# Rolling the middle four turns of an unrolled chunk pipeline into a hardware loop, and reordering the first loads of a language-model tower

## Chip, cores and metric

The kernel runs on one core of a Trainium2 chip. The metric is the device time of one execution in microseconds, as the median of several runs. The trace is one execution recorded by the hardware profiler; its span reaches from the first to the last instruction.

## What is computed

4096 tokens (16 sequences of 256) go through one block of a small language model, all in float32, with D = 256. Cut to its core:

```python
h = w0[x] @ w1 * (x != 0) * 16                       # gather of 512-wide rows, then 512 -> 256
# attention part on layernorm(h): RWKV time mixing, then channel mixing
k, v, r = mix_k(h) @ wk, mix_v(h) @ wv, sigmoid(mix_r(h) @ wr)
x = x + (r * wkv_scan(k, v)) @ wo                    # scan along the 256 tokens of a sequence
x = x + sigmoid(mix(h) @ cwr) * (square(relu(mix(h) @ cwk)) @ cwv)      # 256 -> 1024 -> 256
h = h + x
# feed-forward part on layernorm(h): both operands quantised to FP4 in blocks of 16
h = h + q(silu(q(x) @ q(w_gate).T) * (q(x) @ q(w_up).T)) @ q(w_down).T   # 256 -> 704 -> 256
```

## The kernel before

The tokens are cut into eight chunks of 512 (two sequences, four tiles of 128 tokens). Each chunk goes through three stages: **a** (gather, embedding, normalisation, k/v/r, scan), **b** (output projection, channel mixing) and **c** (quantised feed-forward). Names of steps begin with their stage; steps with **w** run once and quantise, transpose and split the feed-forward weights on the chip. The five engines run at the same time, each through its own list in `ORDER`: a list of (step, lag) pairs. `walk` goes through turns t; in turn t an engine does, in its list's order, each step for chunk t - lag. With lags from -1 to 2 there are eleven turns, t = -1 to 9, and turns 2 to 7 have every chunk step in them. Before, `walk` is an ordinary Python loop, so all eleven turns are written out in the program, and every semaphore wait has a constant as its target.

Order between engines is kept by hand with semaphores that count up through the whole program. `signal(...)` makes 33 of them; SyncE (SP) first adds a start value to each. `ch.times(n, plus)` works out the count that a wait for chunk `ch` needs, and `Signal.count` and `at` use it. Each engine works its list strictly in order, so a wait holds everything behind it on that engine.

At the start, SP issues the loads: token ids, `w1`, then (behind the 33 start values) `wk`, `wv`, `wr` (into `kvr_s`), `w_gate` and `w_up` (into `kkT` by another name), `w_down` (into `hqT`), `cwk`, `wo`, `cwr`, `cwv`. ScalarE (ACT) issues the eleven per-channel parameter vectors (`par`, 128x2 elements each). GpSimd (POOL) gathers embedding rows, two tiles at a time into two buffers (L424); the second pair is gathered once TensorE has transposed the first (turn_a, L488). TensorE (PE) then multiplies by `w1` (emb, L500), ACT writes `h0`, VectorE (DVE) takes its statistics (`a_stat`, L904), POOL makes the coefficients (L432 to L454), ACT normalises (L708), PE transposes (L510), ACT and DVE mix (L731, L918), PE projects (L528).

DVE's list in turn -1 is `w_quant0`, `a_stat`; in turn 0 it begins with `w_quant1`, `a_mix`. `w_quant0` stands behind the parameters on DVE (`rest`, L1150) and needs `w_gate`. PE waits for `wk`, `wv`, `wr` only in front of the first k projection:

```python
if w == 0:
    pe.wait_ge(s_kvr, 48)
```

Of the kernel before, what the change touches and what calls it, by code (L numbers as in the profile page):

```python
# [34 lines left out]
P = 128  # L35
# [8 lines left out]
GP = 88  # L44
# [46 lines left out]
class Chunk:  # L91

    def __init__(self, base):
        self.base, self.parity = base, base % UNROLL

    def times(self, n, plus=0):
        return self.base * n + plus

    def back(self, n):  # L100
        return Chunk(self.base - n)

    def exists(self):
        return 0 <= self.base < CHUNKS

class Signal:
# [8 lines left out]
        return ch.times(self.per, AHEAD * self.per + n)  # L116

def walk(name, steps):

    lags = [lag for order in ORDER.values() for _, lag in order]
    for t in range(min(lags), CHUNKS + max(lags)):
        for step, lag in ORDER[name]:
            ch = Chunk(t - lag)
            if ch.exists() and not (step[0] == "w" and ch.base > 0):
                steps[step](ch)

class Jobs:
# [50 lines left out]
def build(nc, x, tok_w0, tok_w1, params, wk, wv, wr, wo, cwk, cwv, cwr, w_gate, w_up, w_down, out):  # L180
    out_tiles = out.rearrange("s (u p) d -> p (s u) d", p=P)

    with ExitStack() as ctx:
# [6 lines left out]
        def sem(name):  # L190
            return ctx.enter_context(nc.semaphore(name))
# [178 lines left out]

        @block.sync
        def _(sp):
            sp.dma_start(ids_i, x.rearrange("s (u p) -> (s u) p", p=P)).then_inc(s_ids, 16)
            sp.dma_start(w1_s[:], tok_w1.rearrange("(k p) d -> p k d", p=P)).then_inc(s_w1, 16)
            for s in signals:
                sp.sem_inc(s.sem, AHEAD * s.per)
            for k, w in enumerate((wk, wv, wr)):
                sp.dma_start(kvr_s[:, k], w.rearrange("(k p) d -> p k d", p=P)).then_inc(s_kvr, 16)
            for k, w in enumerate((w_gate, w_up)):
                sp.dma_start(raw_up[:, k * GJ:(k + 1) * GJ, :], w.rearrange("(j p) d -> p j d", p=GP)).then_inc(s_raw[k], 16)  # L380
            sp.dma_start(raw_down, w_down.rearrange("(h p) n -> p h n", p=P)).then_inc(s_raw[2], 16)
# [11 lines left out]
            walk("sp", {"c_down0": store(0), "c_down1": store(1)})  # L393
            for j in range(2):
                sp.wait_ge(stored[j].sem, 16 * (AHEAD + CHUNKS))

        @block.gpsimd
        def _(pool):
# [11 lines left out]
            def gather(j):  # L410
                def step(ch):
                    s = ch.parity
                    if j == 0:
                        A.wait_full(pool, ch.back(1), "xt3")
                        A.wait_emptied(pool, ch.back(2), "e1")
                        here = bass.ds(ch.times(TILES), TILES)
                        nc.gpsimd.tensor_copy(ids_now[:, s, :], ids_col[:, 0, here]).then_inc(ids_cut.sem, 1)
                        nc.gpsimd.tensor_copy(mask_now[:, s, :], ids_col[:, 1, here]).then_inc(ids_cut.sem, 1)
                        hold(pool, ids_cut, ch, 2)
                    else:  # L420
                        hold(pool, a_full, ch, A.names.index("xt1") + 1)
                    for q in range(2):
                        t = 2 * j + q
                        pool.indirect_dma_start(rows[:, q, :], None, tok_w0,  # L424
                                                bass.IndirectOffsetOnAxis(ap=ids_now[:, s, t:t + 1], axis=0)
                                                ).then_inc(rows_in[q], 16)
                return step

            def coefficients(ch, sc, mv, coef, done=0):
# [43 lines left out]
            walk("pool", {"gather0": gather(0), "gather1": gather(1), "a_coef": coef_a, "b_sum": sum_b, "b_coef": coef_b, "c_coef0": coef_c(0), "c_coef1": coef_c(1)})  # L473

        @block.tensor
        def _(pe):
            pe.wait_ge(s_ident, 3)
            pe.wait_ge(s_idf, 5)
            nc.tensor.transpose(psA[:, 0, 0:NT], ids_f[:, 0, :], ident[0:NT, 0:NT])
            nc.tensor.transpose(psA[:, 0, NT:2 * NT], ids_f[:, 2, :], ident[0:NT, 0:NT]).then_inc(s_idt, 1)  # L480

            def turn_a(j):
                def step(ch):
                    for t in (2 * j, 2 * j + 1):
                        pe.wait_ge(rows_in[t % 2], ch.times(32, 16 * (j + 1)))
                        A.wait_free(pe, ch, f"xt{t}")
                        for k in range(KE):
                            mm = nc.tensor.transpose(psA[:, A.slot(f"xt{t}"), k * P:(k + 1) * P],  # L488
                                                     rows[:, t % 2, k * P:(k + 1) * P], ident[:])
                        mm.then_inc(a_full.sem, 1)  # L490
                return step

            def emb(j):
                def step(ch):
                    A.wait_free(pe, ch, f"e{j}")
                    pe.wait_ge(s_w1, 16)
# [21 lines left out]
            def project(name):  # L518
                w = "kvr".index(name)

                def step(ch):
                    at(pe, a_mixed, ch, 2 * (w + 1))
                    if w == 0:
                        pe.wait_ge(s_kvr, 48)
# [135 lines left out]
            def each(fn, name, n):  # L660
                return {f"{name}{j}": fn(j) for j in range(n)}

            walk("pe", {**each(turn_a, "a_turn", 2), **each(emb, "a_emb", 2), "a_cols": cols_a,
                            **{f"a_{w}": project(w) for w in "kvr"}, **each(out_b, "b_out", 2), "b_cols": cols_b,
                            "b_gate": gate_b, **each(key, "b_key", 4), **each(value, "b_value", 2), **each(cols_c, "c_cols", 2),
                            **each(up, "c_up", TILES), **each(turn_c, "c_turn", TILES), **each(down, "c_down", 2),
# [1 line left out]

        @block.scalar
        def _(act):  # L670
            with nc.allow_non_contiguous_dma(reason="one value per channel"):
                for k, v in enumerate(params):
                    act.dma_start(par[:, k, :], v.rearrange("(h p) -> p h", p=P)).then_inc(s_par, 16)
# [201 lines left out]
            def each(fn, name, n):  # L875
                return {f"{name}{j}": fn(j) for j in range(n)}

            walk("act", {**each(turn_a, "a_turn", 2), **each(emb, "a_emb", 2), "a_norm": norm_a, "a_y": y_a,
                              "a_cols": cols_a, "a_part": part_a, **{f"a_{w}": project(w) for w in "kvr"},
                              "a_wkv1": lambda ch: exponentials(ch, EXPS[0:4]), "a_wkv2": lambda ch: exponentials(ch, EXPS[4:10]),  # L880
                              "a_wkv3": lambda ch: exponentials(ch, EXPS[10:14]), "b_norm": norm_b, "b_cols": cols_b,
# [4 lines left out]
        def _(dve):  # L886
# [265 lines left out]
            def each(fn, name, n):  # L1152
                return {f"{name}{j}": fn(j) for j in range(n)}

            walk("dve", {"a_stat": emb, "a_mix": mix_a, **{f"a_wkv{k}": lambda ch, k=k: wkv_a(ch, k) for k in range(1, 5)},
                              "b_x1": out_b, "b_mix": mix_b, "b_low": low_b, "w_key": key_w, **each(value, "b_value", 2), **each(statistics_c, "c_stat", 2), **each(quant_c, "c_norm", 2),
                              **each(up, "c_up", TILES), **each(quant_up, "c_quant", TILES), **each(down, "c_down", 2), **each(quant_w, "w_quant", 3),
                              **each(split_w, "w_split", 2), **each(split_c, "c_split", 2)})
# [24 lines left out]
```

## Time and profile before

| | |
|---|---|
| median of 3 runs | 807.54 us (807.33 to 812.4) |
| profiled execution | 812.4 us, span 810.5 us, mean granted TensorE clock 0.949 |
| PE / DVE / ACT / POOL busy | 88% / 81% / 58% / 20% of the span |
| period of a full turn in the middle | 88.3 us, once 86.8 us |
| first gather issued, first row transposed | 5.96 us, 14.54 us |

The profiled execution is the slowest of the three shown, 4.9 us above their median. A timeline row gives start, length, engine, source line, operation and what it writes and reads; in brackets the idle time of the engine before it and what ended it. SPq and ACTq are the queues by which SP and ACT issue DMAs. Rows of the kernel before carry the line numbers of the kernel before.

### The profile page before, as it was taken

The page shows a single profiled execution, that of the slowest core. Times are in us where ns is not written, and L with a number is a line of the kernel's source. Part 1 is how long each engine was busy: PE and PEld are TensorE (multiplying, and loading weights), DVE is VectorE, ACT ScalarE, POOL GpSimd, SP SyncE. Part 2 cuts the span into 40 slices and gives each one's busy share as a digit, 9 for nine tenths or more (in the row PEclk, how much of TensorE's full clock was granted, in tenths as well). Part 3 has the DMA queues.
Part 4 walks back from the last instruction along what each step waited for, and adds up shares of the span by engine and source line. Part 5 has one row for each costly group of instructions (what it writes and reads, how often), then busy time and mean ns, then how long its engine had stood idle before and what let it go on. Part 6 is the DMA issues. An engine that isn't in the chain of part 4 may idle for free.

```text
span 810.5 us, 9889 instructions
## 1 busy us (share of the span) xinstructions
PE 712.5 (88%) x3310; PEld 572.7 (71%) x3310; DVE 652.5 (81%) x1131; ACT 473.6 (58%) x834; POOL 163.6 (20%) x244
## 2 busy tenths in 40 slices
PE   2363789899999899999999999989999999699767
PEld 2231666687688777886688768877788668688665
DVE  2988487898799987898789979998789878983875
ACT  1158468567765668477756776566847774562211
POOL 2223140324022401322022402240132001200000
PEclk9866889999999999999999999999999999899979
DMA  8400000001010000000010001000000000000000
GB/s 194 160 26 26 1 27 0 27 1 27 0 40 14 25 2 27 28 1 26 1 52 2 27 0 40 14 27 1 27 27 1 0 1 27 0 1 14 14 0 27
DMA packets 14904, 19.34 MB, mean 24 GB/s; under 512 B 3942, under 2 KB 12294, under 8 KB 14854
## 3 DMA queue, kind: packets, MB, share of 16 engines
q1 hardware_dynamic: 9302, 10.31, 4.2%
q0 software_dynamic: 2560, 8.39, 3.5%
q10 hardware_dynamic: 2992, 0.01, 0.2%
q8 instruction: 27, 0.44, 0.2%
q14 instruction: 23, 0.19, 0.1%
HBM read 14.51 MB, written 4.19 MB: 23 GB/s over the span
## 4 chain that ended last, share of the span: by engine, by line
PE 53%; DVE 22%; issue 8%; POOL 8%; ACT 6%; DMA 2%; POOLq 0%; DVEq 0%; ACTq 0%
PE psB L537 15%; PE psC L632 10%; PE psB L563 9%; PE psA L528 9%; PE psC L605 5%; DVE mix L918 2%; DMA rows<-L_tok_w,ids_now 2%; PE psC L619 2%; DVE top L349 2%; DVE hq L1097 2%; POOL sc_a L451 1%; ACT kT L708 1%; PE psA L510 1%; DVE top L904 1%; DVE magic L360 1%
## 5 line engine op out<-in xcount | busy, mean ns | idle before, releaser
L537 PE MATMUL psB<-cwv_s,kkT 128*128 128x256 f32 x512 | 113.9, 380 | 0.7 <-ACT kkT L815 0.7
L537 PEld LDWEIGHTS psB<-cwv_s,kkT 128*128 128x128 f32 x512 | 96.0, 190 | 18.0 <-ACT kkT L815 5.6
L605 PE MATMUL psC<-up_hi,xq_hi 128*128 128x352 f32 x256 | 90.3, 353 | 13.2 <-DVE xq_lo L1145 13.0
L424 POOL DMA_INDIRECT rows<-L_tok_w,ids_now x32 | 42.4, 1325 | 273.1 <-PE psA L488 261.5
L528 PE MATMUL psA<-mix,kvr_s 128*128 128x512 f32 x192 | 90.7, 618 | 5.8 <-DVE mix L918 3.5
L632 PE MATMUL psC<-downT,hqT 128*128 128x256 f32 (+1 forms) x384 | 94.9, 392 | 0.0
L632 PEld LDWEIGHTS psC<-downT,hqT 128*128 128x128 f32 (+1 forms) x384 | 68.8, 189 | 23.5 <-issue 15.9
L605 PE MATMUL psC<-up_lo,xq_hi 128*128 128x352 f32 x256 | 84.6, 331 | 0.0
L605 PE MATMUL psC<-up_hi,xq_lo 128*128 128x352 f32 x256 | 84.4, 330 | 0.0
L918 DVE SCALAR_TENSOR_TENSOR mix<-hT,rest,mix 128x512 f32<-128x512 f32 x80 | 54.4, 746 | 24.7 <-ACT mix L731 24.7
L528 PEld LDWEIGHTS psA<-mix,kvr_s 128*128 128x128 f32 x192 | 37.0, 198 | 45.2 <-issue 40.8
L605 PEld LDWEIGHTS psC<-up_hi,xq_hi 128*128 128x128 f32 x256 | 50.1, 196 | 16.9 <-DVE xq_lo L1145 15.7
L563 PE MATMUL psB<-key_hi,cwk_hi 128*128 128x512 f32 x128 | 60.6, 474 | 0.4 <-ACT rr L822 0.4
L500 PE MATMUL psA<-w_s,rowsT 128*128 128x256 f32 x256 | 59.8, 388 | 0.4 <-ACT rowsT L686 0.4
L500 PEld LDWEIGHTS psA<-w_s,rowsT 128*128 128x128 f32 x256 | 49.4, 196 | 7.5 <-ACT rowsT L686 0.7
L563 PE MATMUL psB<-key_lo,cwk_hi 128*128 128x512 f32 x128 | 53.5, 418 | 0.0
L563 PE MATMUL psB<-key_hi,cwk_lo 128*128 128x512 f32 x128 | 53.2, 415 | 0.0
L731 ACT ACTIVATE mix<-hT,par 128x512 f32<-128x512 f32 x80 | 50.9, 716 | 1.1
L838 ACT CAST xq_hi<-psC 128x512 fp32r<-128x512 f32 x16 | 9.4, 587 | 70.0 <-PE psC L591 69.9
L605 PEld LDWEIGHTS psC<-up_lo,xq_hi 128*128 128x128 f32 x256 | 50.0, 195 | 0.5
L852 ACT COPY hqT<-psC 128x512 f32<-128x512 f32 x32 | 18.6, 581 | 53.5 <-PE psC L619 53.5
L605 PEld LDWEIGHTS psC<-up_hi,xq_lo 128*128 128x128 f32 x256 | 49.8, 195 | 0.0
(159 smaller groups left out, 1510.0 us busy)
## 6 DMA issues: line engine op xcount, KB each, us to landing
out<-h SPq DMA_DIRECT2D x16, 256.0 KB, 2.1
mix<-L_attn_cwk SPq DMA_DIRECT2D x1, 1024.0 KB, 15.7
cwv_s<-L_attn_cwv SPq DMA_DIRECT2D x1, 1024.0 KB, 15.8
kkT<-L_ffn_w_gate SPq DMA_DIRECT2D x1, 704.0 KB
kkT<-L_ffn_w_up SPq DMA_DIRECT2D x1, 704.0 KB
hqT<-L_ffn_w_down SPq DMA_DIRECT2D x1, 704.0 KB, 17.6
w_s<-L_tok_w SPq DMA_DIRECT2D x1, 512.0 KB, 4.1
rows<-L_tok_w,ids_now POOLq DMA_INDIRECT x32, 4.4
```

The costliest lines, as they stand in the source:

```text
L349: op = nc.vector.tensor_reduce(big, blocks(data, nb), AX_X, ALU.max, apply_absolute_value=True)
L424: pool.indirect_dma_start(rows[:, q, :], None, tok_w0, bass.IndirectOffsetOnAxis(ap=ids_now[:, s, t:t + 1], axis=0)).then_inc(rows_in[q], 16)
L500: mm = nc.tensor.matmul(psA[:, A.slot(f"e{j}"), q * D:(q + 1) * D], rowsT[:, q, k, :], w1_s[:, k, :], start=(k == 0), stop=(k == KE - 1))
L528: mm = nc.tensor.matmul(psA[:, A.slot(f"{name}{d}")], kvr_s[:, w, k, d * P:(d + 1) * P], mix[:, w, k].rearrange("p c t -> p (c t)"), start ...
L537: mm = nc.tensor.matmul(psB[:, B.slot(name), q * D:(q + 1) * D], lhsT[:, k, (2 * j + q) * P:(2 * j + q + 1) * P], weight[:, k, :], start=( ...
L563: mm = nc.tensor.matmul(psB[:, B.slot(f"kk{m}")], a[:, k, m * P:(m + 1) * P], b[:, k], start=(k == 0 and p == 0), stop=(k == H - 1 and p = ...
L605: mm = nc.tensor.matmul(psC[:, C.slot(name), f, 0:INTER // 2], a[:, k, t * P:(t + 1) * P], b[:, w, k, f * (INTER // 2):(f + 1) * (INTER // ...
L619: mm = nc.tensor.transpose(psC[0:n, C.slot(name), k // 4, (k % 4) * P:(k % 4 + 1) * P], hq[:, t, k * P:k * P + n], ident[:])
L632: mm = nc.tensor.matmul(psC[:, C.slot(name), 0, q * D:(q + 1) * D], hqT[0:n, q, k, :], downT[0:n, k, :], start=(k == 0), stop=(k == KI - 1))
L731: nc.scalar.activation(dst[:, w, d], src[:, d, :, 1:ROW], ACT.Identity, scale=col(m, d)).then_inc(sig.sem, 1)
L852: nc.scalar.copy(dst[:, 0:4, :], ps[:, slot, 0].rearrange("p (k n) -> p k n", k=4))
L918: nc.vector.scalar_tensor_tensor(out=dst[:, w, d], in0=src[:, d, :, 0:T], scalar=rest[:, PARAMS.index(m) - MIXES, d:d + 1], in1=dst[:, w, ...
```

## The change

Four things are changed.

`walk` now writes out turns -1 to 1, then opens a hardware loop (`Fori`) of 2 iterations whose body holds two turns (2 and 3, then 4 and 5), and writes out turns 6 to 9. Inside the body a chunk's number is a register value, so wait targets are register values too, and SP's stores have an address taken from a register.

SP sets the 33 start values before any load, issues the eleven parameter vectors itself, between `w_gate` and `w_up`, and issues `wk`, `wv`, `wr` behind `w_down`.

PE waits for `w1` and for `wk`, `wv`, `wr` once, before its first turn. The two gather semaphores are one, and PE waits for both tiles of a pair before it transposes the first.

```diff
     def times(self, n, plus=0):
-        return self.base * n + plus
+        v = self.base * n + plus
+        return v if self.i is None else self.i * (UNROLL * n) + v
...
+    looped = (CHUNKS + min(lags) - max(lags)) // UNROLL
...
+    for t in range(min(lags), max(lags)):
+        iteration(None, t)
+    with engine.Fori(0, looped) as i:
+        for t in range(max(lags), max(lags) + UNROLL):
+            iteration(i, t)
+    for t in range(max(lags) + UNROLL * looped, CHUNKS + max(lags)):
+        iteration(None, t)
...
-        rows_in = [sem(f"rows_in{q}") for q in range(2)]
+        rows_in = sem("rows_in")
...
+            for s in signals:
+                sp.sem_inc(s.sem, AHEAD * s.per)
             sp.dma_start(ids_i, ...)
             sp.dma_start(w1_s[:], ...)
-            for s in signals:
-                sp.sem_inc(s.sem, AHEAD * s.per)
+            sp.dma_start(raw_up[:, 0:GJ, :], w_gate...)
+            for k, v in enumerate(params):
+                sp.dma_start(par[:, k, :], ...)
+            sp.dma_start(raw_up[:, GJ:2 * GJ, :], w_up...)
+            sp.dma_start(raw_down, w_down...)
             for k, w in enumerate((wk, wv, wr)):
                 sp.dma_start(kvr_s[:, k], ...)
-            for k, w in enumerate((w_gate, w_up)):
-                sp.dma_start(raw_up[:, k * GJ:(k + 1) * GJ, :], ...)
-            sp.dma_start(raw_down, ...)
...
             # tensor
+            pe.wait_ge(s_w1, 16)
+            pe.wait_ge(s_kvr, 48)
...
+                    pe.wait_ge(rows_in, ch.times(16 * TILES, 32 * (j + 1)))
                     for t in (2 * j, 2 * j + 1):
-                        pe.wait_ge(rows_in[t % 2], ch.times(32, 16 * (j + 1)))
```

On SP, at the start of the program, the loads stand like this in the kernel before (`hq` is the buffer of the token ids, `w1_s` that of `w1`):

```order
L373 DMA hq<-x 32x128
L374 DMA w1_s<-L0_tok_w1 128x4x256
L378 DMA kvr_s<-L0_attn_wk 128x2x256
L378 DMA kvr_s<-L0_attn_wv 128x2x256
L378 DMA kvr_s<-L0_attn_wr 128x2x256
L380 DMA kkT<-L0_ffn_w_gate 88x8x256
L380 DMA kkT<-L0_ffn_w_up 88x8x256
L381 DMA hqT<-L0_ffn_w_down 128x2x704
```

and like this in the changed one, with nine more parameter rows at the dots:

```order
L387 DMA hq<-x 32x128
L388 DMA w1_s<-L0_tok_w1 128x4x256
L389 DMA kkT<-L0_ffn_w_gate 88x8x256
L392 DMA par<-L0_attn_ln1_g 128x2x1
...
L392 DMA par<-L0_attn_cm_mix_r 128x2x1
L393 DMA kkT<-L0_ffn_w_up 88x8x256
L394 DMA hqT<-L0_ffn_w_down 128x2x704
L396 DMA kvr_s<-L0_attn_wk 128x2x256
L396 DMA kvr_s<-L0_attn_wv 128x2x256
L396 DMA kvr_s<-L0_attn_wr 128x2x256
```

The k/v/r weights moved from third place to behind the three feed-forward weights and the parameters.

On PE, the first transposes of gathered rows, in the kernel before:

```order
L488 MATMUL psA<-ident,rows 128x128 [waits a_act,rows_in0]
L488 MATMUL psA<-ident,rows 128x128 x3
L488 MATMUL psA<-ident,rows 128x128 [waits a_act,rows_in1]
L488 MATMUL psA<-ident,rows 128x128 x3
L500 MATMUL psA<-w_s,rowsT 128x256 [waits a_act,s_w1]
```

and in the changed one:

```order
L505 MATMUL psA<-ident,rows 128x128 [waits rows_in,a_act,s_kvr,s_w1]
L505 MATMUL psA<-ident,rows 128x128 x3
L505 MATMUL psA<-ident,rows 128x128 [waits a_act]
L505 MATMUL psA<-ident,rows 128x128 x3
L516 MATMUL psA<-w_s,rowsT 128x256 [waits a_act]
```

The very first transpose now stands behind both gathers, `w1` and the k/v/r weights.

On DVE, the entry of the loop in the changed kernel, where the first quantisation of a body begins:

```order
L134 UNCONDITIONAL_BRANCH
L134 ISA
L338 ISA [waits c_dve]
L361 TENSOR_REDUCE top<-hq 128x44 [waits quant]
L359 REGISTER_ALU
L363 TENSOR_SCALAR top<-top 128x44 [waits quant]
L359 REGISTER_ALU
L365 RECIPROCAL top<-top 128x44 [waits quant]
```

A register operation now stands between each two steps, where before there was none. The program's own lists give, per loop body of two turns, 232 register operations on DVE, 134 on ACT, 99 on PE and 38 on POOL. The body holds 560 instructions on DVE and 385 on ACT.

## Rows read from the trace of the kernel before

**Rows 1.** The page: span, and busy time of PE and DVE.

```profile
span 810.5 us, 9889 instructions
...
PE 712.5 (88%) x3310; PEld 572.7 (71%) x3310; DVE 652.5 (81%) x1131; ACT 473.6 (58%) x834; POOL 163.6 (20%) x244
```

**Rows 2.** Busy time in two full turns; columns: stretch, length, engines' busy us, clock, DMA.

```profile
274.95:363.27 88.32, 85.68 (x410) 69.50 (x409) 75.52 (x134) 58.47 (x104) 19.86 (x29) 0.98 0.06 19
...
451.57:538.34 86.77, 84.12 (x410) 68.23 (x409) 75.54 (x134) 58.45 (x104) 19.86 (x29) 1.00 0.07 19
```

**Rows 3.** Waits in 274.95 to 363.27: us in total, times, longest.

```profile
DVE mix L918 <- ACT mix L731: 2.9, 1, 2.9
...
PE psA L510 <- ACT kT L708: 1.9, 1, 1.9
...
PE psC L605 <- DVE xq_lo L1145: 0.7, 1, 0.7
```

**Rows 4.** Timeline of the first 20 us: SP's and ACT's DMA issues.

```profile
0.73 0.39 SPq L373 DMA_DIRECT2D hq<-x  x1
1.18 0.41 SPq L374 DMA_DIRECT2D w_s<-L_tok_w  x1
3.58 0.37 SPq L378 DMA_DIRECT2D kvr_s<-L_attn_wk  x1
...
5.88 0.49 ACTq L673 DMA_DIRECT2D par<-L_attn_cm_mix_r  x1
6.02 5.76 SPq L381 DMA_DIRECT2D hqT<-L_ffn_w_down  x1
```

**Rows 5.** DMA issues with size and median us from issue to landing.

```profile
hqT<-L_ffn_w_down SPq DMA_DIRECT2D x1, 704.0 KB, 17.6
...
hq<-x SPq DMA_DIRECT2D x1, 16.0 KB, 1.9
```

**Rows 6.** Timeline of the first 50 us, the rows from the first gather to the first mix.

```profile
15.92 1.11 PE L488 MATMUL psA<-ident,rows 128*128 128x128 f32 x4 [0.26 <-DMA rows<-L_tok_w,ids_now]
16.57 0.20 ACT L676 ACTIVATE decay<-par 128x2 f32<-128x2 f32 x1 [8.88 <-DMA par<-L_attn_cm_mix_r]
17.09 2.34 DVE L349 TENSOR_REDUCE hq<-kkT 88x64 f32<-88x1024 f32 x2
19.09 0.95 POOL L424 DMA_INDIRECT rows<-L_tok_w,ids_now  x1 [0.30 <-issue]
26.92 0.66 PE L488 MATMUL psA<-ident,rows 128*128 128x128 f32 x4 [0.83 <-DMA rows<-L_tok_w,ids_now]
29.61 2.35 DVE L366 TENSOR_TENSOR kkT<-kkT,hq 88x1024 f32<-88x1024 f32 x2
31.13 0.84 ACT L699 ACTIVATE h<-psA,mask_now 128x256 f32<-128x256 f32 x2 [2.93 <-PE psA L500]
32.00 1.41 DVE L904 BATCH_NORM_STATS2 top<-h 128x6 f32<-128x256 f32 x4
48.40 4.05 DVE L918 SCALAR_TENSOR_TENSOR mix<-hT,rest,mix 128x512 f32<-128x512 f32 x6
```

**Rows 7.** The first 35 us in stretches of 2.5 us; the last number is GB/s.

```profile
7.50:10.00 2.50, 0.00 (x0) 0.00 (x0) 0.00 (x0) 0.19 (x1) 0.94 (x1) 1.00 0.98 272
10.00:12.50 2.50, 0.00 (x0) 0.00 (x0) 0.00 (x0) 0.00 (x0) 0.00 (x0) 1.00 0.90 193
...
17.50:20.00 2.50, 2.50 (x6) 2.05 (x7) 2.50 (x5) 0.24 (x1) 1.85 (x2) 1.00 1.08 221
```

**Rows 8.** Timeline: two DVE steps of a quantisation in the middle of the run.

```profile
257.94 0.89 DVE L349 TENSOR_REDUCE top<-hq 128x44 f32<-128x704 f32 x1
258.87 0.19 DVE L351 TENSOR_SCALAR top<-top 128x44 f32<-128x44 f32 x1
259.09 0.43 DVE L353 RECIPROCAL top<-top 128x44 f32<-128x44 f32 x1
```

**Rows 9.** The page: DMA queues (q10 has ACT's parameters); packets, MB, share.

```profile
q10 hardware_dynamic: 2992, 0.01, 0.2%
q8 instruction: 27, 0.44, 0.2%
...
q14 instruction: 23, 0.19, 0.1%
```

More of the change, by code:

```diff
@@ L91, with __init__ @@
 class Chunk:
-    def __init__(self, base):
-        self.base, self.parity = base, base % UNROLL
+    def __init__(self, i, base):
+        self.i, self.base, self.parity = i, base, base % UNROLL
     def times(self, n, plus=0):
-        return self.base * n + plus
+        v = self.base * n + plus
+        return v if self.i is None else self.i * (UNROLL * n) + v
     def back(self, n):
-        return Chunk(self.base - n)
+        return Chunk(self.i, self.base - n)
     def exists(self):
-        return 0 <= self.base < CHUNKS
+        return self.i is not None or 0 <= self.base < CHUNKS
 class Signal:
@@ L116, in count, with walk, iteration @@
         return ch.times(self.per, AHEAD * self.per + n)
-def walk(name, steps):
+def walk(engine, name, steps):
     lags = [lag for order in ORDER.values() for _, lag in order]
-    for t in range(min(lags), CHUNKS + max(lags)):
+    looped = (CHUNKS + min(lags) - max(lags)) // UNROLL
+    def iteration(i, t):
         for step, lag in ORDER[name]:
-            ch = Chunk(t - lag)
-            if ch.exists() and not (step[0] == "w" and ch.base > 0):
+            ch = Chunk(i, t - lag)
+            once = step[0] == "w"
+            if ch.exists() and not (once and (i is not None or ch.base > 0)):
                 steps[step](ch)
+    for t in range(min(lags), max(lags)):
[5 more added lines that the diff above has]
+        iteration(None, t)
 class Jobs:
@@ L372, in _ @@
         def _(sp):
+            for s in signals:
+                sp.sem_inc(s.sem, AHEAD * s.per)
             sp.dma_start(ids_i, x.rearrange("s (u p) -> (s u) p", p=P)).then_inc(s_ids, 16)
             sp.dma_start(w1_s[:], tok_w1.rearrange("(k p) d -> p k d", p=P)).then_inc(s_w1, 16)
-            for s in signals:
-                sp.sem_inc(s.sem, AHEAD * s.per)
+            sp.dma_start(raw_up[:, 0:GJ, :], w_gate.rearrange("(j p) d -> p j d", p=GP)).then_inc(s_raw[0], 16)
+            with nc.allow_non_contiguous_dma(reason="one value per channel"):
+                for k, v in enumerate(params):
+                    sp.dma_start(par[:, k, :], v.rearrange("(h p) -> p h", p=P)).then_inc(s_par, 16)
+            sp.dma_start(raw_up[:, GJ:2 * GJ, :], w_up.rearrange("(j p) d -> p j d", p=GP)).then_inc(s_raw[1], 16)
+            sp.dma_start(raw_down, w_down.rearrange("(h p) n -> p h n", p=P)).then_inc(s_raw[2], 16)
             for k, w in enumerate((wk, wv, wr)):
                 sp.dma_start(kvr_s[:, k], w.rearrange("(k p) d -> p k d", p=P)).then_inc(s_kvr, 16)
-            for k, w in enumerate((w_gate, w_up)):
-                sp.dma_start(raw_up[:, k * GJ:(k + 1) * GJ, :], w.rearrange("(j p) d -> p j d", p=GP)).then_inc(s_raw[k], 16)
-            sp.dma_start(raw_down, w_down.rearrange("(h p) n -> p h n", p=P)).then_inc(s_raw[2], 16)
             sp.dma_start(raw_key, cwk.rearrange("(k p) d -> p k d", p=P)).then_inc(s_raw[3], 16)
@@ L391, in store @@
                 return step
-            walk("sp", {"c_down0": store(0), "c_down1": store(1)})
+            walk(sp, "sp", {"c_down0": store(0), "c_down1": store(1)})
             for j in range(2):
@@ L425, in step @@
                                                 bass.IndirectOffsetOnAxis(ap=ids_now[:, s, t:t + 1], axis=0)
-                                                ).then_inc(rows_in[q], 16)
+                                                ).then_inc(rows_in, 16)
                 return step
@@ L471, in coef_c @@
                 return step
-            walk("pool", {"gather0": gather(0), "gather1": gather(1), "a_coef": coef_a, "b_sum": sum_b, "b_coef": coef_b, "c_coef0": coef_c(0), "c_coef1": coef_c(1)})
+            walk(pool, "pool", {"gather0": gather(0), "gather1": gather(1), "a_coef": coef_a, "b_sum": sum_b, "b_coef": coef_b, "c_coef0": coef_c(0), "c_coef1": coef_c(1)})
         @block.tensor
@@ L495, in step @@
                     A.wait_free(pe, ch, f"e{j}")
-                    pe.wait_ge(s_w1, 16)
                     for q in range(2):
@@ L522, in step @@
                     at(pe, a_mixed, ch, 2 * (w + 1))
-                    if w == 0:
-                        pe.wait_ge(s_kvr, 48)
                     for d in range(H):
@@ L661, in each @@
                 return {f"{name}{j}": fn(j) for j in range(n)}
-            walk("pe", {**each(turn_a, "a_turn", 2), **each(emb, "a_emb", 2), "a_cols": cols_a,
+            walk(pe, "pe", {**each(turn_a, "a_turn", 2), **each(emb, "a_emb", 2), "a_cols": cols_a,
                             **{f"a_{w}": project(w) for w in "kvr"}, **each(out_b, "b_out", 2), "b_cols": cols_b,
@@ L670, in _ @@
         def _(act):
-            with nc.allow_non_contiguous_dma(reason="one value per channel"):
-                for k, v in enumerate(params):
-                    act.dma_start(par[:, k, :], v.rearrange("(h p) -> p h", p=P)).then_inc(s_par, 16)
             act.wait_ge(s_par, 16 * len(PARAMS))
@@ L876, in each @@
                 return {f"{name}{j}": fn(j) for j in range(n)}
-            walk("act", {**each(turn_a, "a_turn", 2), **each(emb, "a_emb", 2), "a_norm": norm_a, "a_y": y_a,
+            walk(act, "act", {**each(turn_a, "a_turn", 2), **each(emb, "a_emb", 2), "a_norm": norm_a, "a_y": y_a,
                               "a_cols": cols_a, "a_part": part_a, **{f"a_{w}": project(w) for w in "kvr"},
@@ L1153, in each @@
                 return {f"{name}{j}": fn(j) for j in range(n)}
-            walk("dve", {"a_stat": emb, "a_mix": mix_a, **{f"a_wkv{k}": lambda ch, k=k: wkv_a(ch, k) for k in range(1, 5)},
+            walk(dve, "dve", {"a_stat": emb, "a_mix": mix_a, **{f"a_wkv{k}": lambda ch, k=k: wkv_a(ch, k) for k in range(1, 5)},
                               "b_x1": out_b, "b_mix": mix_b, "b_low": low_b, "w_key": key_w, **each(value, "b_value", 2), **each(statistics_c, "c_stat", 2), **each(quant_c, "c_norm", 2),
```

## Prediction, made before the changed kernel was run

> **What bounds the kernel now.** I read the page first: PE is busy 712.5 of 810.5 us and DVE 652.5 [rows 1], so PE is nearly the bound but has 98 us without work. Then I cut the span at a step that comes once per turn. A full turn takes 88.32 us with PE busy 85.68, and one turn takes 86.77 at a full clock [rows 2]. So the middle is a PE stream with about 2.6 us of holes per turn, and the waits name them: 1.9 us for the normalised rows of stage a (L510 for ACT's L708) and 0.7 us for a split [rows 3]. DVE has 12.8 us per turn without work (88.32 - 75.52) but is one link of the chain into the 1.9 us wait. The rest of PE's idle time lies at the two ends. At the start nothing is transposed until gathered rows are there, and the first k projection comes near 50 us [rows 6]. This front end is a strict chain, and two arms of it end together: `h0` is written at 31.97 (31.13 + 0.84) and `w_quant0` on DVE ends at 31.96 (29.61 + 2.35); `a_stat` starts at 32.00 [rows 6]. After that DVE works without a hole until `a_mix` at 48.40. A microsecond lost on PE's arm is therefore lost for the whole program, while one gained on DVE's arm alone gains nothing.
>
> **Start values first.** SP issues `w1` at 1.18 for 0.41 and the next load at 3.58 [rows 4]; between them stand the 33 start values: 1.99 us, 60 ns each. They now stand ahead of the ids, so ids, gathers and all loads begin 2.0 us later. Alone this would be +2.0 on PE's arm.
>
> **Parameters on SP.** Eleven issues at 0.49 us each [rows 4] hold SP for 5.4 us between `w_gate` and `w_up`. `w_up` is then issued near 0.73 + 2.0 + 0.45 + 0.45 + 0.5 + 5.4 = 9.5 (ids, `w1`, `w_gate` ahead of them). Meanwhile `w1` and `w_gate`, 0.52 + 0.72 = 1.24 MB, move at 190 to 270 GB/s [rows 7] in about 4.6 to 6.5 us from 4.5 on, so the queue runs nearly dry for at most 1.5 us. What is gained: the last vector lands near 12 (9.2 plus the 1.9 of a small load [rows 5], behind a queue nearly empty), where before it landed at 16.57 [rows 6]. DVE can start `w_quant0` some 5 us sooner and ends it near 27 to 28. By the tie above this is worth nothing unless PE's arm is faster too. ACT loses its 5.9 us of issuing, during which it had nothing else to do.
>
> **The k/v/r weights last, and waited for first.** This is the largest term. PE's first transpose of gathered rows now waits for `wk`, `wv`, `wr`, and behind it on PE wait both transposes, the embedding, and through the transposes the gather of tiles 2 and 3 on POOL. When do they land? No row shows their landing, so I bound it from two sides. First, `w_down` was the last of exactly the same set (ids, `w1`, k/v/r, three feed-forward weights: 3.47 MB) and landed 17.6 us after its issue at 6.02, at 23.6 [rows 4, 5]. With the 2.0 us later start and up to 1.5 us of a dry queue: at most 27. Second, by bytes: from about 11 on, `w_up`, `w_down` and k/v/r (2.23 MB) and the first two gathers (0.52 MB) at 221 to 272 GB/s [rows 7] take 10 to 12.5 us: 21 to 23.5. I take 23.5, nearer to the second, since at 23.6 the old queue had also moved part of what stands behind `w_down`. The first tile's transposes then run 23.5 to 24.6 and the second's start at 24.6 instead of 15.92 [rows 6]: **+8.7 us**, with ends +6 and +12. The gathers of tiles 2 and 3 follow as before; the last one was issued at 19.09 and its transposes began at 26.92 [rows 6], behind the loads. Less of the load queue is left by then (some 1.7 MB instead of 3), so I take 1.5 us off.
>
> **One semaphore per pair.** In the first chunk tile 3 arrives about 1.5 us after tile 2 and their copies no longer overlap that: +0.9 us (a transpose group of 0.66 us [rows 6] and the start of ACT's copy). Later pairs are gathered tens of microseconds ahead: 0. The start together: 8.7 - 1.5 + 0.9 = **+8.1 us**; the 2.0 us of the start values is inside the 23.5. Everything behind `a_stat` shifts as a whole, since all loads have landed by then.
>
> **Register operations.** Per turn DVE gets 116 more, ACT 67, PE 50, POOL 19. Nothing in the trace shows one; the nearest row is the 60 ns of a start value on SP [rows 4]. If all of DVE's were in series with its work, a turn would grow by 7.0 us, four turns by 28: the upper end. But DVE's steps show how they are covered: the reduction runs 0.89 us, the next step starts 40 ns after it ends, runs 0.19, and the one after starts 30 ns later [rows 8]. The register operation stands behind the issue of a step and ahead of the wait for it, so it runs while the step does, and 60 ns fits even under 190. What is not covered is a register operation between two waits of which the first was really waited for. On the path to the 1.9 us wait I count some 7 on POOL's coefficients and as many on DVE and ACT: 12 x 0.06 = 0.7 us per turn, **+2.9 us** for four turns. The lower end is 0: that path has no gain to give. PE's own 50 are 3 us per turn of sequencer time beside 85.7 of work.
>
> **The backward branch.** Each engine takes it once, from turn 3 to 4. Instructions are fetched by DMA, 50 packets of 0.63 MB for 9889 instructions, 64 bytes each [rows 1, 9]. PE's body is some 1,780 of these (820 matmuls, as many weight loads, 136 others). No row shows a jump back. The low bound is 0.1, the high 5 (two fetches one after the other, with their start). I take one small load, 1.9 us [rows 5], plus 0.5 for refilling: **+2.4 us**. DVE's share is hidden by its 2.9 us wait before `a_mix` [rows 3], ACT's and POOL's lie in waits; PE's is not, since its work right behind the branch (`c_up0`) feeds DVE's next step. 
>
> **Sum.** 8.1 + 2.9 + 2.4 = 13.4 us. Against the profiled execution (span 810.5, 812.4 in all) that gives 825.8. That execution lies 4.9 us above the median of 807.54; against the median it is **821 us**.
>
> **Rivals.** (1) The loop is free: only the front end moves, 807.5 + 8.1, near 816, down to 813.5 with k/v/r at 21. For it: PE's queue and the 0.19 us step of [rows 8]. Against it: five hand-overs in a row on POOL. (2) The register operations are in series, because a wait on a register value or the operation itself is dearer than 60 ns: +10 to +28 on top of the start, 825 to 843, over 830 as a rule. For it: DVE has only 12.8 us per turn to spare [rows 2] and sits on the path. It decides from about 100 ns uncovered at every second operation. (3) Faster: the loads in one queue serve the gathers sooner, as the parameters' 2992 tiny packets [rows 9] no longer take turns with them, the k/v/r weights are in before 15.9 us, and DVE's earlier `w_quant0` becomes usable. It would give up to 5 us (the parameters' lead), 803. Against it: 2.23 MB behind the parameters would have to move in 5 us, 450 GB/s, where rows show 272. (4) The k/v/r weights land near 17, only a little behind the rows, and the loop is free: 808 to 812, no change that can be told.
>
> **How the numbers follow.** About 1% is what a measurement of this kernel can tell from no change, 815.6 on the slow side. Forecast (816.5 to 827): 0.57. Rival 1 (813 to 816.5): 0.18, of which a third is above the bound. Rival 2: 0.12. Rival 4: 0.10. Rival 3: 0.03. The range leaves out rivals 3 and 4 and the dear end of rival 2: 813 to 832. Slower by over 1%: 0.57 + 0.06 + 0.12, and some of what rival 1 holds near its edge, 0.79. Within 1%: 0.18. Faster: 0.03.
>
> **What the profile after would show.** PE's first transposes of rows at 22 to 26 us, released by the k/v/r load; DVE's first reduction near 12 to 13; a hole on DVE between `w_quant0` and `a_stat` of some 12 us; `a_mix` near 56.5. Full turns written out (6, 7) of 88.3 as before, turns in the loop some 0.7 longer, with the wait at the transposes of the normalised rows grown by that. One hole of 2 to 3 us on PE where turn 4 begins. I am wrong if k/v/r land much sooner or later, if DVE's gaps of 30 to 40 ns grow at each step, or if the jump costs several fetches.

## Result and profile after

The changed kernel takes 823.62 us in the median of 4 runs (823.26 to 825.82); the kernel before, run beside it, 809.97 (807.33 to 815.7, 4 runs). The ratio is 1.0166 with a 95% interval of 1.0132 to 1.020: slower by some 13.5 us. The profiled execution took 825.33 us, its span grew from 810.5 to 823.5.

The page of the changed kernel; answer to [rows 1] and, in the last two rows, to [rows 9]:

```profile
span 823.5 us, 10791 instructions
...
PE 711.8 (86%) x3310; PEld 570.8 (69%) x3310; DVE 653.7 (79%) x1131; ACT 474.8 (58%) x834; POOL 167.0 (20%) x244
...
q8 instruction: 29, 0.48, 0.2%
q14 instruction: 33, 0.27, 0.1%
```

902 more instructions were executed, about what the 503 register operations of a loop body add when it runs twice. PE, DVE and ACT are busy within 1.2 us of before; POOL is busy 3.4 us longer, 3.2 of it in one gather issue (below). So nearly all of the 13 us are idle time. Where it lies, the timeline of the start shows (start, length, engine, line, operation; answer to [rows 4, 6]):

```profile
2.67 0.40 SPq L387 DMA_DIRECT2D hq<-x  x1
4.12 0.43 SPq L392 DMA_DIRECT2D par<-L_attn_ln_g  x1
8.05 1.24 SPq L392 DMA_DIRECT2D par<-L_attn_tm_mix_v  x1
13.22 0.52 SPq L393 DMA_DIRECT2D kkT<-L_ffn_w_up  x1
14.56 0.47 SPq L396 DMA_DIRECT2D kvr_s<-L_attn_wk  x1
16.05 0.47 SPq L396 DMA_DIRECT2D kvr_s<-L_attn_wr  x1
16.18 2.34 DVE L361 TENSOR_REDUCE hq<-kkT 88x64 f32<-88x1024 f32 x2
24.97 1.94 PE L505 MATMUL psA<-ident,rows 128*128 128x128 f32 x8 [19.01 <-DMA kvr_s<-L_attn_wr]
26.42 2.35 DVE L376 TENSOR_TENSOR kkT<-kkT,hq 88x1024 f32<-88x1024 f32 x2
27.72 4.14 POOL L439 DMA_INDIRECT rows<-L_tok_w,ids_now  x1 [17.70 <-PE psA L505]
28.69 2.35 DVE L378 TENSOR_TENSOR kkT<-kkT,hq 88x1024 f32<-88x1024 f32 x2
32.17 0.95 POOL L439 DMA_INDIRECT rows<-L_tok_w,ids_now  x1 [0.30 <-issue]
36.25 1.45 PE L505 MATMUL psA<-ident,rows 128*128 128x128 f32 x8 [4.14 <-DMA rows<-L_tok_w,ids_now]
37.67 4.96 PE L516 MATMUL psA<-w_s,rowsT 128*128 128x256 f32 x16
43.60 1.41 DVE L915 BATCH_NORM_STATS2 top<-h 128x6 f32<-128x256 f32 x4 [12.56 <-ACT h L710]
60.01 4.05 DVE L929 SCALAR_TENSOR_TENSOR mix<-hT,rest,mix 128x512 f32<-128x512 f32 x6
```

PE sat 19.01 us in front of the first gathered rows, and what let it go was the load of `wr`. `a_stat` starts at 43.60 instead of 32.00, and `a_mix` at 60.01 instead of 48.40: +11.6 us both, so nothing behind the front end absorbs it, as the tie in [rows 6] said. DVE had a hole of 12.56 us before `a_stat`.

The rest of the program is nearly as long as before. The last power step of POOL's stage-a coefficients comes once per turn and serves as a mark: it stood at 186.61 and 626.68 before, a stretch of five turns, 440.07 us, four of them turns 2 to 5; the changed kernel has it at 199.31 and 640.98, 441.67. So the looped stretch is 1.6 us longer in this pair of traces. But the granted clock was not the same in both. A written-out turn takes 86.77 us where the clock is full throughout (1.00, 2.4 GHz) and 88.3 where it averages 0.98 [rows 2]. Before, one of the five turns ran at 1.00; in the changed kernel two did. The run wait_early (below), which has no loop, also had two, and is the fair comparison (same stretch in each of the three traces, then one turn of the changed kernel; columns as in [rows 2]):

```profile
186.61:626.68 440.07, 426.86 (x2042) 346.36 (x2041) 377.64 (x666) 292.26 (x515) 99.30 (x146) 0.98 0.06 19
186.70:625.17 438.47, 425.37 (x2042) 344.85 (x2041) 377.64 (x666) 292.34 (x516) 99.38 (x146) 0.99 0.06 19
199.31:640.98 441.67, 426.47 (x2043) 344.69 (x2042) 378.81 (x666) 293.57 (x516) 98.68 (x145) 0.99 0.06 19
374.50:463.94 89.44, 85.77 (x418) 69.55 (x417) 79.01 (x140) 60.45 (x105) 19.14 (x29) 1.00 0.06 19
```

At an equal share of full clock the looped stretch is 3.2 us longer (441.67 against 438.47). Most of it is in the turn of the last row, the first behind the jump back: 89.44 us at a clock of 1.00, where a written-out turn takes 86.77.

### The profile page after: what moved, and what is told of

Same layout as the page of the kernel before. It is cut to its first block, busy times and chain, and to the rows that moved or that the text cites. A ratio compares the mean times of both kernels' runs of the same rounds, so it can differ in the third digit from the quotient of the medians.

```text
span 823.5 us, 10791 instructions
## 1 busy us (share of the span) xinstructions
PE 711.8 (86%) x3310; PEld 570.8 (69%) x3310; DVE 653.7 (79%) x1131; ACT 474.8 (58%) x834; POOL 167.0 (20%) x244
## 4 chain that ended last, share of the span: by engine, by line
PE 53%; DVE 23%; issue 8%; ACT 6%; POOL 5%; SPq 2%; DMA 2%; DVEq 0%; POOLq 0%; ACTq 0%
PE psB L551 16%; PE psC L646 9%; PE psB L577 9%; PE psA L542 7%; PE psC L619 6%; DVE top L361 2%; DVE mix L929 2%; PE psC L633 2%; DVE hq L1108 2%; DVE hq L367 1%; DVE hq L374 1%; DVE hq L376 1%; DVE magic L370 1%; DVE magic L372 1%; ACT kT L719 1%
## 5 line engine op out<-in xcount | busy, mean ns | idle before, releaser
L439 POOL DMA_INDIRECT rows<-L_tok_w,ids_now x32 | 45.3, 1415 | 283.6 <-PE psA L505 271.6
```

Of the source, the lines that this page charges most:

```text
L439: pool.indirect_dma_start(rows[:, q, :], None, tok_w0, bass.IndirectOffsetOnAxis(ap=ids_now[:, s, t:t + 1], axis=0)).then_inc(rows_in, 16)
```

## Experiments

Ratios are against the kernel before, run on the same chip beside each, with 95% intervals.

**start_only.** The start of the changed kernel, turns written out:

```diff
-    with engine.Fori(0, looped) as i:
-        for t in range(max(lags), max(lags) + UNROLL):
-            iteration(i, t)
+    for t in range(min(lags), CHUNKS + max(lags)):
+        ...
```

> The changed start (start values first, parameters and k/v/r weights in the new order, PE's early wait, one gather semaphore), all eleven turns written out. Theory A, the start is nearly the whole loss: a_stat starts near 43.6 as in the changed kernel against 32.0, +11.6 us, ratio near 1.014. Theory B, as predicted before the run (start +8.1, loop +5.3): ratio near 1.010, with a_stat near 40.

824.14 us against 813.65, ratio 1.014 (1.0093 to 1.0187); `a_stat` at 44.80. The start alone makes the whole loss within the interval. The interval also holds theory B's 1.010; it is the trace that decides for theory A. In this execution the k/v/r weights came 2 us later than in the changed kernel's.

**loop_only.** The loop with the start of the kernel before:

```diff
-walk("pe", {...})
+walk(pe, "pe", {...})        # Fori(0, 2) over turns 2..5, as in the change
```

> The start of the kernel before, with the hardware loop of the changed one. Theory A: register operations are covered and only the jump back costs, a hole of 2.2 us on DVE of which the wait before a_mix takes some: 0 to +2 us, ratio 1.000 to 1.003, turns of 88.3 as before. Theory B (predicted): 0.7 us per turn and 2.4 for the jump, +5.3 us, ratio 1.0066.

812.76 against 813.65, ratio 0.9997 (0.9968 to 1.0026). The upper end is 2.1 us; the 5.3 us that I had forecast are outside. But the runs were not granted the same clock: the median is 0.955 over the runs of loop_only and 0.946 over those of the kernel before beside it. An estimate from these runs: a straight line through time against clock of the 29 runs of the kernel before falls by 0.6 us for each 0.001 of clock, and loop_only's 12 runs lie 3.6 us above that line on average, give or take 1.2. That agrees with the 3.2 us of the traces above: the loop costs some 3 us at a given clock, and a higher clock gave them back. All three looped kernels have this higher clock (medians 0.953 to 0.955, the others 0.946 to 0.950); why is not shown. Its trace has one hole, in DVE's timeline, where turn 4 begins:

```profile
359.50 1.29 DVE L1062 TENSOR_TENSOR key_lo<-mix,key_hi 128x512 fp32r<-128x512 f32 x2
362.97 0.89 DVE L361 TENSOR_REDUCE top<-hq 128x44 f32<-128x704 f32 x1 [2.17 <-issue]
363.89 0.19 DVE L363 TENSOR_SCALAR top<-top 128x44 f32<-128x44 f32 x1
364.11 0.43 DVE L365 RECIPROCAL top<-top 128x44 f32<-128x44 f32 x1
```

"issue" says that DVE waited for nothing the profile shows. The hole stands at this place in all three looped traces (2.17 to 2.25 us) and in none of the others. Beside it stands the second finding: with a register operation between each two steps, the gaps are still 30 to 40 ns (363.89 + 0.19 to 364.11), as in [rows 8]. Between such DVE steps register operations cost nothing.

**loop_one_pass.** The loop is given one pass, so that nobody jumps back:

```diff
-    looped = (CHUNKS + min(lags) - max(lags)) // UNROLL
+    looped = 1
```

> As loop_only, but the loop runs once: turns 2 and 3 use register values, no engine jumps back, turns 4 to 9 are written out. Theory A (the jump is the loop's cost): the DVE hole of 2.2 us is gone and the ratio is 1.000. Theory B (register operations cost 0.7 us a turn): +1.5 us for two turns, ratio 1.002, and the two turns are longer than 88.3. If the jump costs nothing either, this and loop_only read the same.

812.98 against 813.65, ratio 0.9989 (0.9959 to 1.0019). It cannot be told from the kernel before, and the trace says why: it has 9904 instructions, 15 more than the kernel before, where loop_only has 10802, 913 more. So the register operations did not run either; with one pass, turns 2 and 3 ran as if they were written out. All turns from the third coefficient step on last 88.3 to 88.4 us but the last one, 86.8, and DVE's hole is gone. The run is a second measurement of the kernel without a loop: at a given clock it lies on the line of the kernel before (0.0 us beside it, by the estimate above). At a clock of 0.957 its two runs took 807.93 and 808.60, loop_only's three 808.79, 811.71 and 811.89. It cannot tell the jump's share of the loop's 3 us from the register operations', and no other run does.

**wait_late.** As start_only, but the k/v/r wait back in its old place:

```diff
             pe.wait_ge(s_w1, 16)
-            pe.wait_ge(s_kvr, 48)
...
+                    if w == 0:
+                        pe.wait_ge(s_kvr, 48)
```

> start_only, but PE waits for the k/v/r weights in front of the first k projection, as before the change. Theory A: PE's early wait is what the start costs; first transposes of rows near 14 to 17 us, gathers of tiles 2 and 3 then collide with less, a_stat at 32 to 35, ratio 1.000 to 1.004. Theory B: the order of the queue itself holds up the gathered rows, so that little is won: a_stat at 39 or later, ratio over 1.009.

814.57 against 813.65, ratio 1.0028 (1.0001 to 1.0054), `a_stat` at 34.34, the second pair's first gather issued at 17.76. The weights are still issued late (14.86 to 16.32; 14.56 to 16.05 in the changed kernel) and no one waits for them. Of the 2.3 us by which `a_stat` is behind, 1.8 are the second pair's embedding, 5.38 us for 3.62, at a mean granted clock of 0.68 for 1.00. This one line on PE is worth about 9 of the 11.4 us of start_only.

**wait_early.** The early wait alone, with k/v/r third in the queue:

```diff
+            pe.wait_ge(s_w1, 16)
+            pe.wait_ge(s_kvr, 48)
...
-                    if w == 0:
-                        pe.wait_ge(s_kvr, 48)
```

> The kernel before with one edit: PE waits for w1 and the k/v/r weights before its first turn, the queue order unchanged (k/v/r third). Theory A, the early wait is dear only because the weights were put last: they are in before the gathered rows (near 10 us), first transposes near 14.5 as before, ratio 1.000. Theory B, the wait is dear wherever they stand: first transposes after 17 us, ratio over 1.003.

812.56 against 813.47, ratio 0.9992 (0.9972 to 1.0012). The second gather pair is issued from 18.07 on, as before (17.84 in the kernel before). `a_stat` starts at 33.62, 1.6 us later, but not by a wait: the second pair's embedding took 5.29 us for 3.62, at a mean granted clock of 0.68 for 1.00. Such a difference between two executions is as large as some shifts read below. Theory A: the wait is free where the weights come first, and the queue order nearly free (wait_late) where the wait is late. Only the two together cost.

**dve_held.** start_only with DVE's first quantisation held back:

```diff
             dve.wait_ge(s_decay, 2)
+            dve.wait_ge(s_kvr, 48)
```

> start_only with one edit: DVE waits for the k/v/r weights before its first step in its list, so its first quantisation starts near 25 us and POOL's gather of tile 2, issued near 27.7, falls beside its reductions and not beside its two-input steps. Theory A (the 4.1 us of that gather's issue is a collision with DVE): the issue takes 0.95 us, a_stat starts at 40 to 40.5, ratio 3 us below start_only. Theory B (it is the DMA engines' load at that time, or chance): the issue still takes about 4 us, a_stat near 43.6 or later.

822.58 against 813.47, ratio 1.0098 (1.007 to 1.0126). Making DVE later by 8.8 us made the kernel no slower: 3.4 us fewer over its kernel before than start_only has by the ratios, though these two were not run side by side. The timeline, with DVE's step at the time of the issue:

```profile
24.94 2.34 DVE L350 TENSOR_REDUCE hq<-kkT 88x64 f32<-88x1024 f32 x2 [8.83 <-issue]
24.95 1.94 PE L494 MATMUL psA<-ident,rows 128*128 128x128 f32 x8 [18.84 <-DMA kvr_s<-L_attn_wr]
27.43 0.95 DVE L354 RECIPROCAL hq<-hq 88x64 f32<-88x64 f32 x2
27.70 0.94 POOL L428 DMA_INDIRECT rows<-L_tok_w,ids_now  x1 [17.48 <-PE psA L494]
28.95 1.32 POOL L428 DMA_INDIRECT rows<-L_tok_w,ids_now  x1 [0.30 <-issue]
39.73 1.40 DVE L904 BATCH_NORM_STATS2 top<-h 128x6 f32<-128x256 f32 x4
```

PE is released at the same time as in the changed kernel (24.95, 24.97) and POOL issues at the same time (27.70, 27.72), at nearly the same DMA load (358 and 362 GB/s from 25 to 30 us). But the issue takes 0.94 us instead of 4.14: when it begins DVE is now in a step with one input (L354), not in L376 and L378, which have two. (The expectation had a reduction there; it had just ended.) `a_stat` comes 3.9 us sooner: the last gather is issued 3.2 us sooner, and the second embedding ran at full clock, 3.69 us for 4.96. That is theory A.

**incs_first.** The start values ahead of the first load, nothing else:

```diff
+            for s in signals:
+                sp.sem_inc(s.sem, AHEAD * s.per)
             sp.dma_start(ids_i, ...)
             sp.dma_start(w1_s[:], ...)
-            for s in signals:
-                sp.sem_inc(s.sem, AHEAD * s.per)
```

> The kernel before with one edit: the 33 start values ahead of the first load. Theory A: ids and all gathers come 2.0 us later and nothing absorbs it, a_stat at 34.0, ratio 1.0025. Theory B: the gathers wait on the DMA queues' load, not on their issue, so the shift is partly absorbed: a_stat at 32 to 33.

814.37 against 813.47, ratio 1.0005 (0.9984 to 1.0027), `a_stat` at 33.41, +1.4 us, between the two theories (34.0, and 32 to 33): a shift absorbed in a small part. The times tell neither.

**rows_merged.** One semaphore for a pair of gathers:

```diff
+                    pe.wait_ge(rows_in, ch.times(16 * TILES, 32 * (j + 1)))
                     for t in (2 * j, 2 * j + 1):
-                        pe.wait_ge(rows_in[t % 2], ch.times(32, 16 * (j + 1)))
```

> The kernel before with one edit: one semaphore for both gathers of a pair, and PE waits for both tiles. Theory A: in the first chunk the first transposes start at 15.9 in place of 14.5, the copies no longer overlap the wait, +1 to +1.5 us on PE's arm, a_stat at 33 to 33.5; later chunks nothing; ratio 1.0015. Theory B: no effect, a_stat at 32.0.

815.02 against 813.35, ratio 1.0022 (1.0001 to 1.0044); `a_stat` at 35.16, the first transposes at 16.46. The direction is as expected in theory A and the ratio within its interval; the shift in this trace, 3.2 us, is larger than the 1 to 1.5 expected, and 1.2 of it is the second embedding at a lower clock (4.83 us at 0.76).

**loads_deferred.** A version meant to be faster than both. SP holds back what nobody needs yet:

```diff
+            sp.dma_start(raw_up[:, 0:GJ, :], w_gate...)
+            for q in range(2):
+                sp.wait_ge(rows_in[q], 16)
+            sp.dma_start(raw_up[:, GJ:2 * GJ, :], w_up...)
+            for q in range(2):
+                sp.wait_ge(rows_in[q], 32)
             # then wk, wv, wr, w_down, cwk, wo, cwr, cwv
```

> A version meant to be faster than the kernel before: after ids, w1 and w_gate SP issues w_up when the first two gathers have landed, and k/v/r, w_down, cwk, wo, cwr, cwv when tiles 2 and 3 have. Theory A: gathers in an empty queue take 4 us in place of 8, the parameters land sooner, both arms of the front end move up: a_stat at 24 to 25 against 32, 7 to 8 us faster, ratio 0.991. Theory B: a weight now lands too late for its first user (w_up at 26, k/v/r at 42, w_down and cwk near 60) and a new wait eats the gain: ratio 0.997 or more.

807.82 against 813.47, ratio 0.9925 (0.9898 to 0.9951): faster by some 6 us, the lowest ratio of all versions run. Its timeline:

```profile
12.07 1.97 PE L492 MATMUL psA<-ident,rows 128*128 128x128 f32 x8 [7.88 <-DMA rows<-L_tok_w,ids_now]
12.37 2.34 DVE L349 TENSOR_REDUCE hq<-kkT 88x64 f32<-88x1024 f32 x2
16.10 1.60 POOL L428 DMA_INDIRECT rows<-L_tok_w,ids_now  x1 [0.30 <-issue]
20.32 1.28 PE L492 MATMUL psA<-ident,rows 128*128 128x128 f32 x8 [1.45 <-DMA rows<-L_tok_w,ids_now]
25.54 0.84 ACT L703 ACTIVATE h<-psA,mask_now 128x256 f32<-128x256 f32 x2 [3.31 <-PE psA L504]
27.15 1.39 DVE L908 BATCH_NORM_STATS2 top<-h 128x6 f32<-128x256 f32 x4
43.55 4.05 DVE L922 SCALAR_TENSOR_TENSOR mix<-hT,rest,mix 128x512 f32<-128x512 f32 x6
```

Both arms moved up by about 5 us. `h0` is there at 26.38, and DVE, which began at 12.37 when the parameters landed, is done at 27.2: DVE's arm now ends last, which is why `a_stat` is at 27.15 and not at the 24 to 25 expected. `a_mix` follows 4.9 us sooner than in [rows 6], with no new wait.

**defer_once.** Only the first of the two holds:

```diff
-            for q in range(2):
-                sp.wait_ge(rows_in[q], 32)
```

> As loads_deferred, but all weights behind w_gate are issued as soon as the first two gathers have landed (near 12.5 us). Theory A: the gathers of tiles 2 and 3 meet the whole load again and take 7 to 8 us in place of 4, the embedding of tiles 2 and 3 ends near 29 and a_stat near 29 to 30; ratio 0.995. Theory B: only the first pair matters, since DVE's arm (first quantisation at 12.4, 14.8 us long) ends at 27.1 anyway: a_stat at 27.2 and the same time as loads_deferred, ratio 0.9925.

810.81 against 813.35, ratio 0.9974 (0.9949 to 1.000). The second pair meets the load again: its transposes start at 22.71 instead of 20.32, `a_stat` at 31.39 behind a hole of 4.21 us on DVE. That is later than the 29 to 30 expected; 2.0 us of it is the second embedding at a lower clock (5.59 us at 0.64). The trace decides for theory A; the second hold carries most of the gain.

**loop_deferred.** The hardware loop with the deferred loads:

```diff
-    for t in range(min(lags), CHUNKS + max(lags)):
+    with engine.Fori(0, looped) as i:        # and the start of loads_deferred
```

> The hardware loop of the changed kernel with the deferred loads. Theory A, the loop is free: the same as loads_deferred, ratio 0.992 to 0.994 to the kernel before, a_stat near 27.2, and the hole of 2.2 us on DVE is there where turn 4 begins. Theory B (the loop costs some 5 us, hidden by the spread in loop_only): ratio 0.998 or more.

807.29 against 813.35, ratio 0.9938 (0.9917 to 0.9958); `a_stat` at 27.52. Taken as they are, the times show no cost of the loop. At a given clock they do, by the same estimate: loads_deferred lies 5.6 us below the line of its kernel before (median clock 0.949), this kernel 2.4 below the line of its own (0.954), 3.2 us dearer. DVE's hole is there too, and this trace shows what becomes of it. PE's waits between 320 and 400 us (who for whom, us in total, times, longest):

```profile
PE psA L544 <- DVE mix L934: 2.0, 1, 2.0
PE psB L526 <- ACT mix L799: 1.0, 1, 1.0
PE psB L553 <- ACT kkT L831: 0.5, 1, 0.5
PE psA L526 <- ACT kT L724: 0.2, 1, 0.2
```

and those of the kernel before in the same stretch are [rows 3] once more, 1.9 for ACT's L708 and 0.7 for the split. Before, DVE waited 2.8 to 2.9 us for `a_mix`'s inputs; that wait swallows most of the jump. PE's 1.9 us shrink to 0.2 and come back as 2.0 at the projection: 3.7 us of waits in place of 2.6. That is 1.1 us of the loop's 3.

## Why the prediction was right in its sum and wrong in its parts

Forecast 821, measured 823.62; +13.4 forecast, +13.65 between the medians run together. The direction, the chain and the cause of the largest term were right. The agreement of the sum is luck in part: two terms were too small and the loop's were too large, and part of what the loop did cost was hidden by a higher clock.

**Start values.** 33 at 60 ns, ids at 2.67 instead of 0.73: right. Alone they moved `a_stat` by 1.4 us (incs_first), for the +2.0 given.

**Parameters on SP.** This step failed. I took 11 x 0.49 = 5.4 us; from 4.12 to 13.22 they took 9.1, since four of them needed 1.03 to 1.32 us each and two some 0.74, while `w1` and `w_gate` were being moved. `w_up` was issued at 13.22 and not at 9.5, and the last vector landed at 15.6 and not near 12, so DVE began at 16.18, 0.9 us sooner than before and not 5. That DVE's lead is worth nothing was right.

**The k/v/r weights.** Landing 24.9 for 23.5, within the bounds of 21 and 27. PE's 16 transposes ran from 24.97 to 26.91, so the second tile's began near 25.9: +10.0 on the 15.92 before, for +8.7. The wait was named as the largest term and shown to be so (wait_late against start_only); the interaction with the queue order is shown by wait_early.

**The second gathers.** I had counted POOL's issue as before. The step "the gathers of tiles 2 and 3 follow as before" failed: the first issue took 4.14 us and not 0.94, and the last gather was issued 13.1 us later than before (32.17 against 19.09), 3.1 more than the tile's shift. dve_held shows that this is DVE. I had listed DVE's earlier start as harmless, and it was not: it put two-input steps where reductions had been. In the emptier queue the rows then came in 4.1 us after the issue instead of 7.8: -3.7, for the -1.5 of the forecast.

**One semaphore, and what I left out.** From the pair's transposes to `a_stat` it takes 7.35 us (36.25 to 43.60) instead of 5.08 (26.92 to 32.00): +2.3, for +0.9. Of it 0.8 are the other tile's transposes; 1.3 are the embedding, 4.96 us for 16 matmuls instead of 3.62, in a stretch (35 to 40 us) with a mean granted clock of 0.68, a mix of its two levels 1.00 and 0.50, after PE had sat 4 us without work. wait_early, with the old start, had the same slow embedding, so these 1.3 us belong to the execution as much as to the change. Together: 10.0 + 3.1 - 3.7 + 2.3 = 11.7, the 11.6 of the trace, for the forecast 8.1.

**Register operations.** Forecast +2.9 (from 12 of them per turn, though the count just before it, 7 and as many again, gives 14 and +3.4). The reasoning from [rows 8], covered by the running step, held between DVE's steps. Whether the 12 uncovered ones cost anything is open: with the jump together the loop costs some 3 us at a given clock, for the 5.3 forecast, and nothing in the medians.

**The backward branch.** Forecast +2.4 on PE. The hole is 2.2 us and is on DVE. PE has none: its last row before the jump ends at 353.06 and the first row behind it starts at 353.09. I had written that DVE's share hides in its wait before `a_mix` and that PE's does not; the first half was right, to some 1 us of PE's waits, and the second half failed. How much of the loop's 3 us is the jump's is not shown beyond that. The Trainium skill, in "Advanced Engine Details and Errata", section "ISA Cache", gives 32 KB for an engine's instructions and 128 KB for TensorE's. At 64 bytes each, DVE's 560 instructions of a body are 36 KB and PE's 1,780 are 114 KB; on those two the traces agree: DVE has a hole and PE has none. That PE's body stayed in its memory does not follow. Queue q8 moved 29 instruction packets where it moved 27 before, though one loop body less is written in the program. Its 0.44 MB before are some 6,900 instructions of 64 bytes, so many as only PE has. Had PE's 114 KB not been fetched again, q8 would have some 7 packets of 16 KB fewer; by this estimate they were fetched again, without a hole. The rule of the Trainium skill in "Runtime: NRT & Kernel Launch", section "Instruction fetch mechanics", of a fetch at a taken branch then fits DVE's 2.2 us; that this hole is a fetch is argued and not shown, since no experiment changed the size of a body.

**Rivals.** Rival 1 (a free loop) was right about the loop's part of the median, not about its cost at a given clock, and with the start at +8.1 would have said 816. Rivals 2, 3 and 4 are out: nothing adds up between register operations, and the k/v/r weights landed at 24.9. Rival 3 did hold something: that the gathers suffer from the loads was true, and emptying the queue in another way (loads_deferred) gave 5 us at `a_stat`.

## What to carry to other kernels

Where a wait stands matters only together with what it waits for: a harmless early wait and a harmless late load cost 9 us here as a pair. At a start bound by small gathers, hold back the loads that nobody needs yet: 0.75% for two waits on a queue. Read the granted clock beside every time: here the loop's cost of some 3 us in 810 was as large as what a clock of 0.953 to 0.955 in place of 0.946 to 0.950 gave back, and the medians alone would have called it free. The gaps between DVE's steps did not grow by the register operations between them, and the engine that stalled at the jump had a wait of its own soon after.

## What the runs showed of the hardware

A gather that POOL issues can be held up by DVE. Beside DVE's two-input TENSOR_TENSOR steps of 1.2 us each the issue took 4.14 us, begun beside a one-input step 0.94, at the same time and with the same DMA load (27.72 in the changed kernel, 27.70 in dve_held). The long issue ended 0.8 us after DVE's last two-input step. The kernel before has both cases: 0.94 us inside a reduction (L349, 17.09 to 19.43 [rows 6]), the first row below, and 5.17 us where stage a's scan meets the key split. The hold is not the same each time: in the last row, from the changed kernel, the issue lies beside the two-input L374 (53.20 to 55.55) and took only 1.83 us, ending soon after the first of its two steps. When it gets in between two steps and when not is open.

```profile
17.84 0.94 POOL L424 DMA_INDIRECT rows<-L_tok_w,ids_now  x1 [9.41 <-PE psA L488]
70.85 1.28 DVE L943 TENSOR_TENSOR mix<-mix,takev 128x512 f32<-128x512 f32 x2
71.18 5.17 POOL L424 DMA_INDIRECT rows<-L_tok_w,ids_now  x1 [25.29 <-PE psA L488]
72.05 1.29 DVE L943 TENSOR_TENSOR keep<-mix,take 128x512 f32<-128x512 f32 x2
73.26 2.28 DVE L1055 TENSOR_TENSOR cwk_lo<-mix,cwk_hi 128x2048 fp32r<-128x2048 f32 x1
53.55 1.83 POOL L439 DMA_INDIRECT rows<-L_tok_w,ids_now  x1 [0.83 <-POOL mask_now L433]
```

The Trainium skill, in "SBUF — State Buffer", section "Who interferes with whom", says that a VectorE instruction with two SBUF inputs contends with a GpSimd instruction that reads SBUF, and that a reduction never does. The rows agree with both halves. The same section of the Trainium skill infers that a TENSOR_TENSOR leaves a GpSimd DMA's descriptor generation alone; for these gathers the 4.14 and 5.17 us differ from that, and the measurement decides.

The issue of a small load is not a fixed price: each 1 KB parameter load took 0.44 to 0.50 us on ACT's queue before, and 0.43 to 1.32 us on SP's in the changed kernel while 1.2 MB were being moved. That the full queue is the reason is not shown.
